# Self-attention scores of a decoder layer: narrower contractions, two PSUM banks filled in turns

## The chip, the cores and the metric

One core of one Trainium2 chip runs the whole kernel. The metric is the device time of one execution in microseconds (us).

## The reference, cut to what matters

A decoder layer with post-layernorm over 16 sequences of 112 tokens, width 256, 16 heads of 16: banded self attention (the band of 128 covers all 112 tokens, so no mask is left), cross attention over 375 context tokens with the top 32 scores per row, and a mixture of 8 experts with the top 2 taken. The change touches the first of these:

```python
qkv = jnp.einsum('btc,oc->bto', x, W_qkv)
...
scores = jnp.einsum('bhqd,bhkd->bhqk', q, k) * scale
...
attn = jax.nn.softmax(scores, axis=-1)
out = jnp.einsum('bhqk,bhkd->bhqd', attn, v)
...
x = _layernorm(x + _L0_attn_ref(x, L0_attn_W_qkv, L0_attn_W_proj, L0_attn_b_proj), axis=-1)
x = _layernorm(x + _L0_xattn_ref(x, ctx_1024, ...), axis=-1)
x = _layernorm(x + _L0_ffn_ref(x, ...), axis=-1)
```

## The kernel before, in words

All operands are fp32 and all weights stay in SBUF. The sequences go through a software pipeline written out by hand: one call of `iteration(A, B, C, D_)` on each engine works on four sequences at once, A (self attention and the projections for the cross attention), B (cross scores and top 32), C (cross output, up projections) and D_ (gates, down projections). The steps from -1 to 2 and the last three are written out; between them a hardware loop runs with two sequences to a pass. Each iteration has seven stages `s` (`PAIRS`), one per pair of score tiles of the cross attention of B.

Attention rows are (head, query) pairs: 16 heads x 112 queries = 1792 rows = 14 tiles of 128 rows, seven for each of the two chunks of 128 features. A matmul for a tile takes `qd_self`, a block-diagonal spread of the scaled queries (features x heads x queries, zero outside the head's own 16 features), as its stationary operand, and the keys `qk_s` as its moving operand (112 columns). A tile of 128 rows touches two heads only, so 32 of the 128 features it contracts over hold something other than zeros; the aligned slice that holds these 32 is 32, 64 or 128 partitions high. SP writes the eight diagonal blocks with eight DMAs (L263).

- `rows_of(t)` (L47) gives the narrowest aligned slice of 32, 64 or 128 partitions that holds a tile's heads. Before the change only `scores` (L813 on, the cross attention) uses it; there each stage fills the banks `s_ps0` and `s_ps1` with one tile each, in the order `TILE_ORDER`.
- `self_scores(A, g)` (TensorE) fills bank `g0` (g even) or `g1` (g odd) with the scores of four tiles (two for g = 3), each over all 128 partitions. In TensorE's order at s = 0 stand: gate broadcast `wbcA` (24 partitions, bf16), self scores 0, gate broadcast `wbcB`, self scores 1; then at s = 1 the transposes of cross probabilities (`probs`, L826), the cross scores of pair 2, expert down projections (L840), self scores 2 and 3, and `turn(g2, att)` (L790). At s = 2 follow `wo`, `probs`, the cross scores of pair 3, and the transposes of the self probabilities (`self_probs`, L810).
- VectorE takes the maxima of a bank (`self_max`, L674): banks 0 and 1 at s = 1, 2 and 3 at s = 2. Its other work is the top 32 of B: `MAX8` and `MATCH_REPLACE8` over 375 columns, four rounds per pair (L650 to L664).
- ScalarE takes the exponentials (`self_exp`, L449) of banks 0 and 1 at s = 1, behind its copies of the gate broadcasts, of the first transposes `t_ps` and a SiLU, and of banks 2 and 3 at s = 2.
- `may_fill` and `is_drained` make an engine wait until a bank's earlier user has emptied it. `mm` (L774) issues every plain matmul.

An fp32 matmul shows up in the trace as two weight loads and two streams; such a load with its stream is called a record here.

Of the kernel before, what the change touches and what calls it, by code (L numbers as in the profile page):

```python
# [5 lines left out]
NB, T, D = 16, 112, 256  # L6
# [4 lines left out]
P = 128  # L11
DC = D // P
# [3 lines left out]
TILES = ROWS // P  # L16
TPC = TILES // DC
# [11 lines left out]
GROUP = 4  # L29
# [6 lines left out]
G0_USES = ["qk", "sc0", "sc2", "pt0", "pt2", "pv", "aoT", "k0", "q", "v01"]  # L36
G1_USES = ["v", "sc1", "sc3", "pt1", "pt3", "ao", "proj", "k1", "x1T", "v2"]
G2_USES = ["coT", "x2T", "up0", "up2", "up4", "up6"]
TILE_ORDER = [0, 2, 4, 6, 1, 5, 3, 10, 8, 12, 7, 9, 11, 13]
Z_USES = ["pv", "co", "wo", "r1", "up1", "up3", "up5", "up7"]  # L40
Y_USES = ["logits", "wT", "wbcA", "wbcB", "y"]
# [4 lines left out]

def rows_of(t):  # L47

    first, last = P * (t % (len(TILE_ORDER) // DC)), P * (t % (len(TILE_ORDER) // DC)) + P - 1
    lo, hi = HD * (first // T), HD * (last // T) + HD  # L50
    for size in (QUAD, 2 * QUAD, P):
        if lo // size == (hi - 1) // size:
            return slice(size * (lo // size), size * (lo // size) + size)
# [22 lines left out]
def wait(eng, sem, value):  # L76

    if not isinstance(value, int) or value > 0:
        eng.wait_ge(sem, value)
# [16 lines left out]
def decoder_kernel(nc, x, xT, ctxT, wqkv, wproj, b_proj, wq, bq, wk, bk, wv, bv, wo, bo,  # L96
# [3 lines left out]
    ACT = mybir.ActivationFunctionType  # L100
    AX = mybir.AxisListType

    with ExitStack() as ctx:
        def sb(name, shape):
            return ctx.enter_context(nc.sbuf_tensor(name, shape, f32))
# [4 lines left out]
        def bank(name):  # L110
            return ctx.enter_context(nc.psum_tensor(name, [P, 512], f32))
# [22 lines left out]
        qk_s = sb("qk_s", [P, 2 * DC, T])  # L134
        v_s = sb("v_s", [T, NH * HV + SPILL])
        qd_self = sb("qd_self", [P, DC, HPC, T])
        nmax_self = sb("nmax_self", [P, TILES])
        e_self = sb("e_self", [P, TILES, T])
# [45 lines left out]
        g0, g1 = bank("g0"), bank("g1")  # L184
# [32 lines left out]
        banks = {"g0": (g0, G0_USES, g0_filled, g0_drained), "g1": (g1, G1_USES, g1_filled, g1_drained),  # L217
                 "g2": (g2, G2_USES, g2_filled, g2_drained), "z": (z_ps, Z_USES, z_filled, z_drained),
                 "y": (y_ps, Y_USES, y_filled, y_drained)}

        def may_fill(eng, which, seq, use):

            _, uses, _, drained = banks[which]
            wait(eng, drained, seq.at(len(uses), uses.index(use)))
# [14 lines left out]
        def is_drained(eng, which, seq, use):  # L239

            _, uses, _, drained = banks[which]
            eng.wait_ge(drained, seq.at(len(uses), uses.index(use) + 1))
# [159 lines left out]
        def _(act):  # L402
# [5 lines left out]
            def copy(dst, src):  # L408
                return nc.scalar.activation(dst, src, ACT.Copy)  # L409
# [27 lines left out]
            def probs_out(seq, s, j):  # L437
                t = 2 * s + j
                act.wait_ge(t_filled, seq.at(TILES, t + 1))
                first = P * TILE_ORDER[t]  # L440
                copy(pT[:, :, first:first + P],
                     t_ps[0:KC, 0:KCH * P].rearrange("p (c r) -> p c r", c=KCH)).then_inc(t_drained, 1)

            def self_exp(A, g):
                which = f"g{g % 2}"
                act.wait_ge(nmax_self_ready, A.at(4, g + 1))
                tiles = range(GROUP * g, min(TILES, GROUP * g + GROUP))
                for t in tiles:
                    last = nc.scalar.activation(e_self[:, t, :], banks[which][0][:, T * (t - tiles[0]):T * (t - tiles[0]) + T],  # L449
                                                ACT.Exp, bias=nmax_self[:, t:t + 1])  # L450
                last.then_inc(banks[which][3], 1)

            def self_probs_out(A, g):
# [313 lines left out]
        def _(pe):  # L767
# [3 lines left out]
            def mm(dst, pairs):  # L771

                for n, (a, b) in enumerate(pairs):
                    last = nc.tensor.matmul(dst, a, b, start=(n == 0), stop=(n == len(pairs) - 1))  # L774
                return last
# [5 lines left out]
            def proj_feat(dst, w, cols, xT_):  # L781

                return mm(dst, [(w[:, c, cols], xT_[:, c, :]) for c in range(DC)])

            def chunk(c):
                return slice(P * c, P * c + P)
# [7 lines left out]

                return picks[:, e:e + 1].to_broadcast([PARTS * NE, P])

            def self_scores(A, g):
                which = f"g{g % 2}"
                may_fill(pe, which, A, f"sc{g}")
                for n, t in enumerate(range(GROUP * g, min(TILES, GROUP * g + GROUP))):  # L800
                    c = t // TPC
                    lhs = qd_self[:, c, :, :].rearrange("p h t -> p (h t)")[:, P * (t % TPC):P * (t % TPC) + P]
                    last = mm(banks[which][0][:, T * n:T * n + T], [(lhs, qk_s[:, DC + c, :])])
                last.then_inc(banks[which][2], 1)

            def self_probs(A, g):
                which = f"g{g % 2}"
                may_fill(pe, which, A, f"pt{g}")
                for n, t in enumerate(range(GROUP * g, min(TILES, GROUP * g + GROUP))):
                    last = nc.tensor.transpose(banks[which][0][0:T, P * n:P * n + P], e_self[:, t, :], ident[:, :])  # L810
                last.then_inc(banks[which][2], 1)

            def scores(seq, s):  # L813
                for j in range(2):
                    wait(pe, s_drained[j], seq.at(PAIRS, s))
                for j in range(2):
                    t = TILE_ORDER[2 * s + j]
                    c, rows = t // TPC, rows_of(t)
# [37 lines left out]
            def pv(C, heads):  # L856
                def chunks(h):
                    first = [HV * (NH * c + h) for c in range(KCH)]
                    return [(vx[C.par][:, first[c]:first[c] + QUAD], pT[:, c, T * h:T * h + T]) for c in range(KCH)]
                return attend(z_ps, heads, chunks)  # L860
# [23 lines left out]
            def gates(D_, use):  # L884

                first = 0 if use == "wbcA" else NE // 2
                may_fill(pe, "y", D_, use)
                for e in range(NE // 2):
                    last = mm(y_ps[:, T * e:T * e + T], [(pick(first + e), partsT[:, :])])
                last.then_inc(y_filled, 1)  # L890
# [6 lines left out]
            def iteration(A, B, C, D_):  # L897
                for s in range(PAIRS):

                    if s == 0:  # L900
                        if A:
                            pe.wait_ge(x_in, A.at(32, 32))
                            may_fill(pe, "g0", A, "qk")
                            for n in range(2 * DC):
                                last = proj_feat(g0[:, T * n:T * n + T], wqkv_s, chunk(n), x0T)
# [37 lines left out]
                    if s == 5:  # L943
                        if C:
                            up(C, 3)
                        if A:
                            is_drained(pe, "g1", A, "x1T")
                            may_fill(pe, "g0", A, "q")
                            for c in range(DC):
                                last = proj_feat(g0[:, T * c:T * c + T], wq_s, chunk(c), x1T)  # L950
# [37 lines left out]
                    if s == 0:  # L988
                        if D_:
                            pe.wait_ge(gate_split, D_.at(2 * PARTS - 1, 2 * PARTS - 1))  # L990
                            may_fill(pe, "y", D_, "wT")
                            nc.tensor.transpose(y_ps[0:NE, 0:T], gate[:, :], ident[0:T, 0:T])
                            mm(y_ps[0:PARTS * NE, T:2 * T], [(gate_parts[:, :, :].rearrange("p n e -> p (n e)"), ident_b[:, :])])\
                                .then_inc(y_filled, 1)
                        if C:
                            pv(C, range(NH // 4, NH // 2))
                            pe.wait_ge(t_drained, C.at(TILES, TILES))
                            pv(C, range(NH // 2, NH)).then_inc(z_filled, 1)
                        if D_:
                            is_drained(pe, "y", D_, "wT")  # L1000
                            gates(D_, "wbcA")
                        if A:
                            pe.wait_ge(qd_self_in, A.at(DIAG, DIAG))
                            self_scores(A, 0)
                        if D_:
                            gates(D_, "wbcB")
                        if A:
                            self_scores(A, 1)
                    if s == 1:
                        if D_:  # L1010
                            down(D_, range(2, 3))
                        if A:
                            self_scores(A, 2)
                            self_scores(A, 3)
                        if C:
                            is_drained(pe, "z", C, "co")
                            may_fill(pe, "g2", C, "coT")
                            turn(g2, att).then_inc(g2_filled, 1)
                    if s == 2:
                        if A:  # L1020
                            self_probs(A, 0)
                            self_probs(A, 1)
                        if D_:
                            down(D_, range(4, 6))
                        if A:
                            self_probs(A, 2)
                            self_probs(A, 3)
                    if s == 3:
# [6 lines left out]
                        if C:  # L1035
                            is_drained(pe, "g2", C, "x2T")
                            may_fill(pe, "z", C, "r1")
                            for c in range(DC):
                                last = proj_feat(z_ps[:, T * c:T * c + T], rw1_s, chunk(c), x2T)
# [18 lines left out]
                    if s == 5:  # L1058
                        if A:
                            values(A)  # L1060
                        if C:
                            up(C, 4)
            steps(pe, iteration)


# [47 lines left out]
```

## Time and profile before

| | us |
|---|---|
| median of 3 runs | 1231.22 (1230.07 to 1234.36) |
| the profiled execution | 1235.2 |
| its span, first to last instruction | 1233.4 |

In the rows below, PE is TensorE's streams, PEld its weight loads, DVE VectorE, ACT ScalarE, POOL GpSimd. A row of a timeline gives start and length in us, engine, line, operation, output<-input, partitions x elements, type and the number of instructions merged; in brackets the idle time ahead of it and what ended that. The end of a stream is modelled, so starts are the safer numbers.

### The profile page before, as it was taken

The numbers are of one execution on the slowest core, as the hardware profiler recorded it, in microseconds if no ns is written. First come the engines' busy times: TensorE is split into PE (matmuls) and PEld (weight loads), VectorE is DVE, ScalarE is ACT, GpSimd is POOL, SyncE is SP. The second block draws the span as 40 slices with busy tenths as digits, with TensorE's granted clock in tenths as the row PEclk, the third lists the DMA queues.
The fourth block names the chain that finished last, engine by engine and source line by source line (L and its number), as shares of the span: only waits on it lengthen the run. The fifth ranks groups of instructions, "written<-read, shape, count | busy, mean of one in ns | idle before, by whom it ended". The sixth has DMA issues, their size and how long they took to land.

```text
span 1233.4 us, 26896 instructions
## 1 busy us (share of the span) xinstructions
PE 1114.0 (90%) x8452; PEld 918.2 (74%) x8452; DVE 1026.8 (83%) x3175; ACT 803.1 (65%) x1982; POOL 461.3 (37%) x710
## 2 busy tenths in 40 slices
PE   3658699999998999989998999989998999999797
PEld 2445478887887888878887878878887888877685
DVE  0389999999997999979998899979999899999410
ACT  1345577686866687666767677666867668675542
POOL 2023225344342535235342525334352434434233
PEclk8978899999998999989999999989999999989798
DMA  3052000000101010000101010010101000000000
GB/s 108 24 219 83 5 25 6 8 26 5 29 5 31 2 29 5 18 19 5 29 2 32 4 29 5 7 29 5 29 2 30 6 8 26 5 6 5 1 5 4
DMA packets 23712, 28.33 MB, mean 23 GB/s; under 512 B 14488, under 2 KB 20352, under 8 KB 23296
## 3 DMA queue, kind: packets, MB, share of 16 engines
q1 hardware_dynamic: 22240, 16.63, 5.1%
q10 hardware_dynamic: 1312, 9.73, 1.9%
q8 instruction: 81, 1.33, 0.4%
q14 instruction: 79, 0.65, 0.2%
HBM read 20.83 MB, written 1.84 MB: 18 GB/s over the span
## 4 chain that ended last, share of the span: by engine, by line
PE 66%; ACT 13%; DVE 11%; issue 7%; SPq 1%; DMA 1%; POOL 1%; ACTq 0%; DVEq 0%; POOLq 0%
PE y_ps L840 18%; PE g L774 15%; PE z_ps L774 9%; PE t_ps L826 6%; PE s_ps L774 6%; PE z_ps L852 5%; DVE topn L656 4%; DVE left L664 3%; ACT hid L471 2%; PE g L810 2%; ACT L590 2%; ACT L587 2%; ACT e_all L434 2%; PE g L852 1%; ACT kT L491 1%
## 5 line engine op out<-in xcount | busy, mean ns | idle before, releaser
L664 DVE MATCH_REPLACE8 left<-topn,left 128x375 f32<-128x375 f32 x672 | 353.3, 533 | 0.0
L656 DVE MAX8 topn<-left 128x8 f32<-128x375 f32 x672 | 344.3, 540 | 3.8
L338 POOL TENSOR_TENSOR e_all<-e_all,e_left 128x375 f32<-128x375 f32 x224 | 216.4, 987 | 116.1 <-ACT e_left L426 114.6
L840 PE MATMUL y_ps<-ew_s,hid 128*112 128x256 f32 x1024 | 240.6, 385 | 0.0
L409 ACT ACTIVATE pT<-t_ps 125x384 f32<-125x384 f32 x224 | 112.6, 503 | 147.9 <-PE t_ps L826 146.4
L840 PEld LDWEIGHTS y_ps<-ew_s,hid 128*112 128x112 f32 x1024 | 177.2, 179 | 40.1 <-issue 5.2
L650 DVE MAX8 top<-s_ps 128x8 f32<-128x375 f32 x224 | 114.4, 546 | 67.3 <-PE s_ps L774 64.3
L331 POOL TENSOR_TENSOR nmax<-top,minus_one 128x2 f32<-128x2 f32 x112 | 21.4, 191 | 396.9 <-DVE top L650 396.7
L826 PEld LDWEIGHTS t_ps<-ident,e_all 128*125 128x125 f32 x672 | 98.6, 193 | 71.4 <-issue 62.5
L357 POOL TENSOR_TENSOR hid<-hid,gate_bc 128x448 f32<-128x448 f32 x128 | 141.1, 1135 | 26.5 <-ACT gate_bc L409 26.5
L826 PE MATMUL t_ps<-ident,e_all 128*125 128x128 f32 x672 | 123.4, 294 | 20.7 <-ACT pT L409 18.4
L774 PE MATMUL z_ps<-x2T,ew_s 128*128 128x112 f32 x1024 | 134.3, 287 | 4.7 <-ACT hid L462 4.7
L434 ACT ACTIVATE e_all<-s_ps,nmax 128x375 f32<-128x375 f32 x224 | 117.4, 581 | 26.5 <-DVE left L660 26.2
L774 PEld LDWEIGHTS z_ps<-x2T,ew_s 128*128 128x128 f32 x1024 | 127.7, 203 | 5.4 <-ACT hid L462 5.4
L426 ACT ACTIVATE e_left<-left,nmax 128x375 f32<-128x375 f32 x224 | 124.7, 615 | 7.0 <-DVE left L664 7.0
L774 PEld LDWEIGHTS g<-x2T,ew_s 128*128 128x128 f32 x1024 | 123.6, 195 | 4.3
L774 PE MATMUL g<-x2T,ew_s 128*128 128x112 f32 x1024 | 126.1, 277 | 0.0
L660 DVE MATCH_REPLACE8 left<-top,s_ps 128x375 f32<-128x375 f32 x224 | 118.8, 537 | 0.0
L774 PE MATMUL s_ps<-kT,qd 32*128 32x375 f32 (+2 forms) x448 | 112.9, 536 | 3.4 <-DMA qd<-attT 3.4
L462 ACT ACTIVATE hid<-z_ps,eb_s 128x112 f32<-128x112 f32 x256 | 71.4, 388 | 39.2 <-PE z_ps L774 39.2
L462 ACT ACTIVATE hid<-g,eb_s 128x112 f32<-128x112 f32 x256 | 70.0, 366 | 28.0 <-PE g L774 27.9
L774 PE MATMUL g<-qk_s,qd_self 128*128 128x112 f32 x448 | 64.7, 295 | 16.8 <-DMA qd_self<-qk_s 15.2
(128 smaller groups left out, 1536.2 us busy)
## 6 DMA issues: line engine op xcount, KB each, us to landing
ew_s<-in_ew ACTq DMA_DIRECT2D x2, 4096.0 KB
ctxT_s<-in_ctxT SPq DMA_DIRECT2D x16, 375.0 KB, 3.6
qd_self<-qk_s SPq DMA_DIRECT2D x128, 14.0 KB, 1.8
qd<-attT SPq DMA_DIRECT2D x128, 14.0 KB, 1.8
x<-in_x SPq DMA_DIRECT2D x16, 112.0 KB, 2.1
x0T<-in_xT SPq DMA_DIRECT2D x16, 112.0 KB, 2.2
out_x<-xo SPq DMA_DIRECT2D x16, 112.0 KB, 1.9
wqkv_s<-in_wqkv SPq DMA_DIRECT2D x1, 768.0 KB, 4.9
```

Source lines behind the costliest of these rows:

```text
L338: nc.gpsimd.tensor_tensor(e_all[p][:, j, :], e_all[p][:, j, :], e_left[:, j, :], ALU.subtract)\
L357: nc.gpsimd.tensor_tensor(hid[:, e, :, :], hid[:, e, :, :], gate_bc[:, e, :].unsqueeze(1).to_broadcast([P, HC, T]), ALU.mult)\
L426: nc.scalar.activation(e_left[:, j, :], left[p][:, j, :], ACT.Exp, bias=nmax[p][:, j:j + 1])\
L434: nc.scalar.activation(e_all[p][:, j, :], s_ps[j][:, 0:NK], ACT.Exp, bias=nmax[p][:, j:j + 1])\
L462: last = nc.scalar.activation(hid[:, e, c, :], banks[which][0][:, T * c:T * c + T], ACT.Identity, bias=eb1_s[:, e, c:c + 1])
L650: nc.vector.max(top1[p][:, j, :], s_ps[j][:, 0:NK]).then_inc(max_ready, 1)
L656: found[j] = step(nc.vector.max(topn[:, j, :], left[p][:, j, :]))
L660: nc.vector.match_replace(left[p][:, j, :], top1[p][:, j, :], s_ps[j][:, 0:NK], LOWEST)\
L664: ins = nc.vector.match_replace(left[p][:, j, :], topn[:, j, :], left[p][:, j, :], LOWEST)
L774: last = nc.tensor.matmul(dst, a, b, start=(n == 0), stop=(n == len(pairs) - 1))
L826: last = nc.tensor.transpose(t_ps[0:KC, P * c:P * c + P], e_all[(seq.par + s) % 2][:, j, KC * c:KC * c + KC], ident[:, :])
L840: last = nc.tensor.matmul(y_ps[0:T, 0:D], hid[:, e, c, :], ew2_s[:, e, c, :], start=False, stop=(e == NE - 1 and c == HC - 1))
```

## The change

The self scores are taken tile by tile in a new order, `SELF_ORDER`, and each contracts only over `rows_of(t)`. Banks `g0` and `g1` are filled together, one tile into the one, one into the other. A half is eight places of the order (six in the second): half 0 has the tiles 0 | 2, 7 | 9 (32 partitions each), 1 | 5, 8 | 12 (64 each); half 1 has 4 | 6, 11 | 13 (32 each) and then 3 and 10 (128 each) into `g0`. Half 0 stands between the two gate broadcasts, half 1 where self scores 2 and 3 stood. `self_exp` puts each tile back in its place. Since a tile of the old first group can now lie in the last bank, the transposes of the self probabilities wait for the last exponentials.

```diff
+SELF_ORDER = [0, 7, 1, 8, 2, 9, 5, 12, 4, 11, 3, 10, 6, 13]
...
             def self_exp(A, g):
                 which = f"g{g % 2}"
                 act.wait_ge(nmax_self_ready, A.at(4, g + 1))
-                tiles = range(GROUP * g, min(TILES, GROUP * g + GROUP))
-                for t in tiles:
-                    last = nc.scalar.activation(e_self[:, t, :], banks[which][0][:, T * (t - tiles[0]):T * (t - tiles[0]) + T],
-                                                ACT.Exp, bias=nmax_self[:, t:t + 1])
+                for n, at in enumerate(range(GROUP * g, min(TILES, GROUP * g + GROUP))):
+                    last = nc.scalar.activation(e_self[:, SELF_ORDER[at], :], banks[which][0][:, T * n:T * n + T],
+                                                ACT.Exp, bias=nmax_self[:, at:at + 1])
                 last.then_inc(banks[which][3], 1)
...
-            def self_scores(A, g):
-                which = f"g{g % 2}"
-                may_fill(pe, which, A, f"sc{g}")
-                for n, t in enumerate(range(GROUP * g, min(TILES, GROUP * g + GROUP))):
-                    c = t // TPC
-                    lhs = qd_self[:, c, :, :].rearrange("p h t -> p (h t)")[:, P * (t % TPC):P * (t % TPC) + P]
-                    last = mm(banks[which][0][:, T * n:T * n + T], [(lhs, qk_s[:, DC + c, :])])
-                last.then_inc(banks[which][2], 1)
+            def self_scores(A, half):
+
+                may_fill(pe, "g0", A, f"sc{2 * half}")
+                may_fill(pe, "g1", A, f"sc{2 * half + 1}")
+                for n in range(GROUP):
+                    for which, at in (("g0", 2 * half * GROUP + n), ("g1", (2 * half + 1) * GROUP + n)):
+                        if at >= TILES:
+                            continue
+                        t = SELF_ORDER[at]
+                        c, rows = t // TPC, rows_of(t)
+                        lhs = qd_self[rows, c, :, :].rearrange("p h t -> p (h t)")[:, P * (t % TPC):P * (t % TPC) + P]
+                        ins = mm(banks[which][0][:, T * n:T * n + T], [(lhs, qk_s[rows, DC + c, :])])
+                        if at in (2 * half * GROUP + GROUP - 1, min(TILES, (2 * half + 2) * GROUP) - 1):
+                            ins.then_inc(banks[which][2], 1)
...
                             self_scores(A, 0)
                         if D_:
                             gates(D_, "wbcB")
+                    if s == 1:
+                        if D_:
+                            down(D_, range(2, 3))
                         if A:
                             self_scores(A, 1)
-                    if s == 1:
-                        if D_:
-                            down(D_, range(2, 3))
-                        if A:
-                            self_scores(A, 2)
-                            self_scores(A, 3)
...
                     if s == 2:
                         if A:
+                            is_drained(pe, "g1", A, "sc3")
                             self_probs(A, 0)
                             self_probs(A, 1)
```

## Rows read from the trace of the kernel before

**Rows 1.** The page, busy time and share of the span by engine.

```profile
PE 1114.0 (90%) x8452; PEld 918.2 (74%) x8452; DVE 1026.8 (83%) x3175; ACT 803.1 (65%) x1982; POOL 461.3 (37%) x710
```

**Rows 2.** VectorE's waits, 205 to 1060 us: us in total, times, longest.

```profile
DVE top L650 <- PE s_ps L774: 46.2, 37, 4.7
```

**Rows 3.** Timeline of VectorE, first cross maximum of s = 3, three of 13.

```profile
211.93 0.56 DVE L650 MAX8 top<-s_ps 128x8 f32<-128x375 f32 x1 [1.25 <-PE s_ps L774]
...
628.30 1.19 DVE L650 MAX8 top<-s_ps 128x8 f32<-128x375 f32 x2 [1.25 <-PE s_ps L774]
...
1051.07 0.56 DVE L650 MAX8 top<-s_ps 128x8 f32<-128x375 f32 x1 [1.25 <-PE s_ps L774]
```

**Rows 4.** The chain of waits, one iteration: start, us, what.

```profile
623.12 1.32 PE g L774 x12
...
627.56 1.26 PE s_ps L774 x4
```

**Rows 5.** Timeline of TensorE's weight loads around the self scores of s = 0.

```profile
612.25 0.21 PEld L774 LDWEIGHTS y_ps<-partsT,picks 24*128 24x128 bf16 x4 [0.17 <-issue]
612.55 0.97 PEld L774 LDWEIGHTS g<-qk_s,qd_self 128*128 128x128 f32 x8
613.62 0.21 PEld L774 LDWEIGHTS y_ps<-partsT,picks 24*128 24x128 bf16 x4
613.92 0.97 PEld L774 LDWEIGHTS g<-qk_s,qd_self 128*128 128x128 f32 x8
614.81 0.41 PEld L826 LDWEIGHTS t_ps<-ident,e_all 128*125 128x125 f32 x3
```

**Rows 6.** Timeline of TensorE's streams, behind those scores and at s = 1.

```profile
614.91 0.51 PE L826 MATMUL t_ps<-ident,e_all 128*125 128x128 f32 x3
...
622.96 1.49 PE L774 MATMUL g<-qk_s,qd_self 128*128 128x112 f32 x12
624.28 0.36 PE L790 MATMUL g<-ident,att 112*128 112x112 f32 x2
```

**Rows 7.** Timeline of TensorE: two loads at full height, in a pair; four streams.

```profile
612.55 0.30 PEld L774 LDWEIGHTS g<-qk_s,qd_self 128*128 128x128 f32 x2
...
615.34 0.19 PEld L774 LDWEIGHTS s_ps<-kT,qd 64*128 64x128 f32 x2
...
615.34 0.90 PE L774 MATMUL s_ps<-kT,qd 64*128 64x375 f32 x4
...
627.40 1.43 PE L774 MATMUL s_ps<-kT,qd 128*128 128x375 f32 x4
```

**Rows 8.** Timeline of TensorE, self attention's product with v.

```profile
635.79 0.97 PE L852 MATMUL g<-pT_self,v_s 112*32 112x112 f32 x32
```

**Rows 9.** Timeline of TensorE's weight loads: 24 columns in bf16, then 32 in fp32.

```profile
609.08 0.09 PEld L774 LDWEIGHTS y_ps<-ident_b,gate_parts 112*24 112x24 bf16 x1 [0.21 <-issue]
609.10 0.16 PEld L852 LDWEIGHTS z_ps<-pT,vx 125*32 125x32 f32 x2
```

**Rows 10.** Timelines of ScalarE and of the weight loads at s = 1.

```profile
620.26 2.07 ACT L449 ACTIVATE e_self<-g,nmax_self 128x112 f32<-128x112 f32 x8
...
622.75 1.52 PEld L774 LDWEIGHTS g<-qk_s,qd_self 128*128 128x128 f32 x12
```

**Rows 11.** Timeline of the first pass, 25 to 57 us.

```profile
29.75 2.58 PEld L774 LDWEIGHTS g<-qk_s,qd_self 128*128 128x128 f32 x12 [0.40 <-ACT e_self L449]
30.32 1.09 ACT L449 ACTIVATE e_self<-g,nmax_self 128x112 f32<-128x112 f32 x4 [0.62 <-DVE nmax_self L674]
...
32.50 1.58 ACT L449 ACTIVATE e_self<-g,nmax_self 128x112 f32<-128x112 f32 x6 [1.09 <-DVE nmax_self L674]
33.64 0.90 PEld L810 LDWEIGHTS g<-ident,e_self 128*112 128x112 f32 x8 [1.30 <-ACT e_self L449]
...
55.57 1.01 DVE L650 MAX8 top<-s_ps 128x8 f32<-128x375 f32 x2 [10.64 <-PE s_ps L774]
```

**Rows 12.** Timeline of VectorE in the second pass.

```profile
71.59 0.62 DVE L674 TENSOR_REDUCE nmax_self<-g 128x4 f32<-128x448 f32 x1 [1.08 <-PE g L774]
```

More of the change, by code:

```diff
@@ L47, in rows_of @@
 def rows_of(t):
-    first, last = P * (t % (len(TILE_ORDER) // DC)), P * (t % (len(TILE_ORDER) // DC)) + P - 1
+    first = P * (t % (len(TILE_ORDER) // DC))
+    last = first + P - 1
     lo, hi = HD * (first // T), HD * (last // T) + HD
@@ L1006, in iteration @@
                             gates(D_, "wbcB")
-                        if A:
-                            self_scores(A, 1)
                     if s == 1:
@@ L1012, in iteration @@
                         if A:
-                            self_scores(A, 2)
-                            self_scores(A, 3)
+                            self_scores(A, 1)
                         if C:
```

## The prediction

> **What bounds the kernel now.** I began with the page. TensorE is busy for 90% of the span and VectorE for 83%: two engines near full, so neither share says which one sets the end [rows 1]. The next view was VectorE's waits between 205 and 1060 us, the steady part. There it sits idle almost only for one thing: the cross scores (`s_ps`), 37 times, 46.2 us in all [rows 2]. VectorE is thus the pace, and TensorE costs time wherever it is late with a cross score. VectorE's timeline shows where. One such wait returns in each sequence, at its fourth pair of tiles (s = 3), and is 1.25 us every time, 13 times from 211.93 to 1051.07 [rows 3]. From the first to the last are 12 iterations, so one takes (1051.07 - 211.93) / 12 = 69.93 us. The chain of waits then tells what TensorE does just before: the last self scores, twelve records from 623.12, and after other matmuls the cross scores at 627.56 for which VectorE waits until 628.30 [rows 3, 4]. All self scores (s = 0 and s = 1) lie ahead of that wait on TensorE's queue. A microsecond taken out of them is one out of the wait, up to 1.25.
>
> **The self scores now.** TensorE does each fp32 matmul as two records (load, stream), so the 14 tiles are 28 records. At s = 0 the weight loads start at 612.25 (first gate broadcast, 4 records), 612.55 (8 records of scores), 613.62 (second broadcast), 613.92 (8 records), 614.81 (the transposes that follow) [rows 5]. The second eight take 614.81 - 613.92 = 0.89, 0.11 a record, and what follows has the same shape of 128 rows. The first eight take 613.62 - 612.55 = 1.07: going over to the 24 rows of the broadcast costs 1.07 - 0.89 = 0.18. A change of row height is thus **0.18 us**. At s = 1, between matmuls of 128 (and 112) rows, twelve records take 624.28 - 622.96 = 1.32, 0.11 each, with no such cost [rows 6].
>
> **What a pair of narrow tiles costs.** The kernel has such pairs already, in the cross scores. With full rows the second load starts 0.11 after the first (two loads in 0.30, one being 0.19); in a pair of 64 rows two loads together take 0.19, so they run side by side. The streams too: four records of 375 columns take 1.43 at full height, some (1.43 - 0.19) / 4 = 0.31 each, and 0.90 in a pair [rows 7]. There a pair stands alone. That several follow each other on the same partitions and keep it up is shown by the self attention's own product with v: 32 records of 112 columns on four strips in 0.97, where one after the other at 0.11 would be 3.5 [rows 8]. I take 0.11 us for a step of two records.
>
> **Half 0 (s = 0).** Eight tiles become two pairs of 32 rows, a change of height, two pairs of 64 rows. From the first broadcast's load to the first transpose stand 614.91 - 612.25 = 2.66 now [rows 5, 6]. After: broadcast, 4 x 0.11 + 0.18, 4 x 0.11 + 0.18, broadcast with its change 0.30, then 0.11 for the transposes' load, which nothing hides any longer. For the first broadcast I have two values: 0.30, as now, if 24 rows to 32 is a change, or 0.17 (four short records) if it is none. The nearest row is a bf16 load of 24 columns at 609.08 with an fp32 load of 32 columns behind it at 609.10, no pause between [rows 9]; I take none. Sum 0.17 + 0.62 + 0.62 + 0.30 + 0.11 = 1.82, **0.84 less**; with the other value 0.71 less.
>
> **Half 1 (s = 1).** Two pairs of 32 rows, then tiles 3 and 10 at full height. It gains 4 steps (0.44) and pays for two changes, 0.20 going in (the load was hidden behind the expert matmul's stream) and 0.18 coming out. 0.20 + 0.44 + 0.18 + 0.44 = 1.26 against 1.32: 0.06 less. So **nearly the whole gain is in half 0**: 0.7 to 0.9 a sequence, I take 0.8.
>
> **New waits, and the queues.** Half 1 now needs both banks empty before its first pair. Now ScalarE ends the eight exponentials at 620.26 + 2.07 = 622.33, and the load is issued at 622.75 [rows 10]: 0.42 to spare. Both move together: those exponentials stand on ScalarE's queue behind its copy of the first `t_ps`, which TensorE fills right behind half 0. If ScalarE did not move, half the gain would go here (0.84 - 0.42). Behind that wait stand, on TensorE, the transposes of `att` and expert matmuls. The added wait ahead of the self transposes (s = 2) is for exponentials that end over 2 us before. VectorE's four maxima stay where they are, their banks full no later. SP, POOL and the DMAs issue the same in the same order; their work lies beside. Bias, order lists and `rows_of` cost nothing: the count of instructions is that of before, but for one semaphore wait. What is late next is the same cross score, by 1.25 - 0.8 = 0.45.
>
> **The start.** In the first pass nothing runs beside. Half 1 starts at 29.75 behind the first four exponentials; now it must see the second four as well, which end at 30.32 + 1.09 = 31.41, or some 0.4 earlier: 1.3 to 1.7 later. The transposes start at 33.64; they would also wait for the last two exponentials (32.50 + 1.58 = 34.08), 0.45 more. VectorE's first cross maximum hangs on all that, having waited 10.64 us [rows 11]. I take +1.8. In the next pass the second maximum waits 1.08 for the second bank, which will be full with the first [rows 12]: -0.9. Net +0.9.
>
> **Sum.** 13 x 0.8 = 10.4, less 0.9: 9.5 us less. The profiled execution took 1235.2 us (span 1233.4, 1.8 around it), so 1225.7 by its own time; it lay 4.0 above the median of 1231.2, which gives **1221.7 us**. With 0.65 to 0.9 a sequence and a start of 0 to +2: 6.5 to 11.7, 1219.5 to 1224.7.
>
> **Rivals.** (a) *The loads of successive pairs don't hide.* In the cross pair the second load on a strip must lie under the first stream for four records to take 0.90 [rows 7], which speaks against it. If it held, a step would be 0.11 + 0.10 (112/375 of 0.31), half 0 would take 0.17 + 2 x (0.84 + 0.18) + 0.30 + 0.11 = 2.62, and nothing is gained: about 1231, with the start 1232. The Trainium skill (TensorE: Matmul & The Clock Gate, Packing small matmuls) has a weight load overlap a running matmul only where the row group differs. By that rule the time would be this rival's; the records of the 128-row scores, 0.11 apart with loads of 0.19, are against it. (b) *Something else holds the s = 3 score*, so that the gain is hidden: for it, three engines feed that point; against it, its 1.25 repeats, and the chain of waits stays on TensorE from the self scores to that score [rows 3, 4]. 1231 as well. (c) *ScalarE doesn't move*: 13 x 0.42 - 0.9 = 4.6 less, 1226.6. (d) *More than counted*: the whole wait of 1.25 goes, 13 x 1.25 = 16.3, 1215 to 1216; it needs half 0 in 1.4, which no row gives. (e) **Slower**: the two banks in turns don't run side by side, so that 28 records stay 28 steps of 0.11 with the changes of half 1 on top, 0.38 a sequence at that same wait: 13 x 0.38 + 1.8 = 6.7 more, 1238. It decides as soon as loads start 0.11 apart within a pair; the cross pairs speak against it.
>
> **Chances.** Forecast 0.70; (a) and (b) together 0.12; (c) 0.08; (d) 0.05; (e) 0.05. About 0.3% (3.7 us) can be told from no change: faster is below 1227.5 and holds forecast, (c) and (d), 0.83; same 0.12; slower 0.05. The range goes from 1216.5, where (d) begins, to 1228.5, past (c); outside stay (e), most of (a) and (b), part of (d).
>
> **What would show it.** Right: loads of `qd_self` in twos, 0.01 apart; the first transposes of s = 1 some 0.8 earlier after the first gate broadcast; half 1 about as long as now; the s = 3 wait near 0.45 in 13 sequences; iterations of 69.1 us; VectorE's first maximum 1 to 2 us later. Wrong: a step in a pair nearer 0.2, a pause of TensorE ahead of half 1, or the s = 3 wait still 1.25.

## The result, and the profile after

The change makes the kernel faster, by less than forecast: a median of 1226.32 us (1220.97 to 1234.01, 20 runs) against 1230.14 (1227.53 to 1235.92, 20 runs), ratio 0.9964 with a 95% interval of 0.9947 to 0.9981. By the ratio that is 4.4 us, between 2.3 and 6.5, where 9.5 were forecast; the medians stand 3.8 apart. The profiled execution took 1223.5 us, its span 1221.7. TensorE's busy time by the page fell by 10.5 us [rows 1], VectorE's not at all:

```profile
PE 1103.5 (90%) x8452; PEld 899.4 (74%) x8452; DVE 1026.8 (84%) x3175; ACT 805.0 (66%) x1982; POOL 460.8 (38%) x710
```

VectorE's waits from 205 to 1060 us, in the order of [rows 2]:

```profile
DVE top L651 <- PE s_ps L775: 36.5, 38, 5.1
```

The wait of the fourth stage, two of 13, in VectorE's timeline:

```profile
215.33 1.16 DVE L651 MAX8 top<-s_ps 128x8 f32<-128x375 f32 x2 [0.34 <-PE s_ps L775]
...
625.98 1.19 DVE L651 MAX8 top<-s_ps 128x8 f32<-128x375 f32 x2 [0.34 <-PE s_ps L775]
```

1.25 [rows 3] has become 0.34, so TensorE comes to that score 0.91 earlier in each sequence. The weight loads of s = 0, to be read beside [rows 5]:

```profile
610.84 0.21 PEld L775 LDWEIGHTS y_ps<-partsT,picks 24*128 24x128 bf16 x4 [0.17 <-issue]
610.95 1.20 PEld L775 LDWEIGHTS g<-qk_s,qd_self 32*128 32x128 f32 x16
612.26 0.21 PEld L775 LDWEIGHTS y_ps<-partsT,picks 24*128 24x128 bf16 x4
612.56 0.40 PEld L833 LDWEIGHTS t_ps<-ident,e_all 128*125 128x125 f32 x3
```

From the first broadcast to the transposes it was 614.81 - 612.25 = 2.56 and is 612.56 - 610.84 = 1.72, with 0.11 behind it for a load that nothing hides any more. The scores' first load starts while the broadcast is still at its loads (610.95, the broadcast's last until 611.05): no change of height there. And half 1 in the chain of waits, beside [rows 4]:

```profile
620.87 1.26 PE g L775 x12
...
625.24 1.26 PE s_ps L775 x4
```

1.32 has become 1.26. So the steady part went as worked out. The start did not. The first pass, beside [rows 11]:

```profile
31.31 0.95 PEld L775 LDWEIGHTS g<-qk_s,qd_self 32*128 32x128 f32 x8 [3.14 <-issue]
...
35.99 1.54 PEld L817 LDWEIGHTS g<-ident,e_self 128*112 128x112 f32 x8 [2.60 <-ACT e_self L450]
...
61.27 1.01 DVE L651 MAX8 top<-s_ps 128x8 f32<-128x375 f32 x2 [11.14 <-PE s_ps L775]
```

VectorE's first cross maximum is 61.27 - 55.57 = 5.70 late. The busy times of ten-microsecond stretches (from:to, length, then each engine's busy time and number of instructions, the granted clock as a share of 2.4 GHz, DMA) say why, first those of before, then those of after:

```profile
20.00:30.00 10.00, 4.00 (x17) 3.73 (x18) 0.96 (x2) 1.09 (x4) 0.00 (x0) 0.60 0.06 12
30.00:40.00 10.00, 7.06 (x66) 5.49 (x66) 2.09 (x6) 5.17 (x15) 0.00 (x0) 0.89 0.00 0
40.00:50.00 10.00, 7.29 (x32) 5.02 (x33) 1.77 (x6) 2.46 (x6) 1.47 (x3) 1.00 0.01 3
```

```profile
20.00:30.00 10.00, 2.33 (x16) 1.86 (x16) 1.16 (x2) 0.88 (x4) 0.00 (x0) 0.56 0.06 12
30.00:40.00 10.00, 6.33 (x29) 5.26 (x30) 0.92 (x2) 4.84 (x15) 0.00 (x0) 0.50 0.00 0
40.00:50.00 10.00, 7.56 (x52) 4.65 (x51) 2.42 (x7) 1.47 (x3) 0.75 (x2) 0.75 0.01 2
```

TensorE is busy for 2.33 us instead of 4.00 from 20 to 30, waits 3 us ahead of half 1, and then works at the lower level (1.2 GHz, 0.50) through the whole of 30 to 40 and half of the next stretch. Four records that the change does not touch show the price of that level, first before, then after:

```profile
35.74 1.03 PE L774 MATMUL z_ps<-wo_s,bv_s 128*112 128x256 f32 x4
```

```profile
39.10 1.91 PE L775 MATMUL z_ps<-wo_s,bv_s 128*112 128x256 f32 x4
```

Between the two profiled executions the span divides so, by the starts of VectorE's first maximum of a sequence:

| stretch | before | after | difference |
|---|---|---|---|
| start to the first maximum | 55.57 | 61.27 | +5.70 |
| two sequences | 126.91 | 125.64 | -1.27 |
| 13 sequences | 906.86 | 895.65 | -11.21 |
| the rest | 144.1 | 139.1 | -5.0 |

The last row goes with the clock and not with the self scores: in the profiles of this document it is 144 to 146 us where the granted clock over it is 0.89, and 139 to 141 where that clock is 0.92 or 0.93, and variants of the changed kernel show both. The times of either kernel fall into a lower and an upper group, with 10 of the changed kernel's 20 in the upper one (from 1227.9; 6 of 12 when repeated) but only 5 of 20 of the kernel before (from 1234.3; about 15 of 55 when repeated), so that the medians stand 3.8 apart where the first three rows give 6.8 and the means of the lower groups 6.9. Whether the change itself makes the longer rest more frequent stayed open.

### The profile page after: what moved, and what is told of

Same layout as the page of the kernel before. It is cut to its first block, busy times and chain, and to the rows that moved or that the text cites. A ratio compares the mean times of both kernels' runs of the same rounds, so it can differ in the third digit from the quotient of the medians.

```text
span 1221.7 us, 26940 instructions
## 1 busy us (share of the span) xinstructions
PE 1103.5 (90%) x8452; PEld 899.4 (74%) x8452; DVE 1026.8 (84%) x3175; ACT 805.0 (66%) x1982; POOL 460.8 (38%) x710
## 4 chain that ended last, share of the span: by engine, by line
PE 61%; ACT 11%; DVE 10%; issue 7%; ACTq 0%; DVEq 0%; POOLq 0%; POOL 0%
PE y_ps L847 18%; PE g L775 11%; PE z_ps L775 8%; PE t_ps L833 6%; PE s_ps L775 6%; PE z_ps L859 5%; DVE topn L657 3%; DVE left L665 3%; ACT hid L472 2%; PE g L817 2%; ACT L591 2%; ACT L588 2%; ACT e_all L436 1%; DVE left L661 1%; ACT kT L492 1%
## 5 line engine op out<-in xcount | busy, mean ns | idle before, releaser
L450 ACT ACTIVATE e_self<-g,nmax_self 128x112 f32<-128x112 f32 x224 | 58.4, 367 | 29.2 <-DVE nmax_self L675 29.0
```

## The experiments

Twelve runs, of the changed kernel and of variants of it, in three sets and one single run. The kernel before ran beside each set, with medians of 1230.15, 1231.35 and 1230.91. The starts come first, since several runs are read from them (us of the first pass: first transpose of the self probabilities, first product with v, first transpose of x1, VectorE's first cross maximum; from the timelines):

| kernel | transposes | product with v | x1 | maximum |
|---|---|---|---|---|
| before | 33.64 | 37.28 | 45.63 | 55.57 |
| changed | 35.99 | 41.53 | 51.34 | 61.27 |
| changed, again | 36.02 | 41.56 | 51.40 | 61.33 |
| first sequence as before | 33.63 | 37.27 | 47.31 | 57.95 |
| the same, again | 33.86 | 37.49 | 45.85 | 55.77 |
| full height | 37.22 | 42.55 | 50.90 | 61.56 |
| half 0 alone | 34.83 | 40.37 | 50.31 | 60.23 |
| pairs of 64 first | 35.52 | 40.85 | 49.20 | 59.85 |
| changed, with fillers | 34.69 | 38.32 | 49.57 | 60.23 |
| without the added wait | 35.81 | 40.37 | 48.72 | 58.65 |
| first as before, with fillers | 32.44 | 36.71 | 45.06 | 56.10 |

**The first sequence as before.**

```diff
             def self_scores(A, half):
+                if is_first(A):
+                    bank_by_bank(A, half)
+                    return
...
-                            is_drained(pe, "g1", A, "sc3")
+                            if not is_first(A):
+                                is_drained(pe, "g1", A, "sc3")
```

> The first sequence alone fills its banks as before (one bank after the other, all 128 partitions, no added wait); every later sequence as in the changed kernel. Theory 1 (the steady gain of 0.91 us a sequence is partly given back at the start: the first pass runs alone, its new waits stretch it and TensorE stays at the lower clock there): VectorE's first cross maximum back at 55 to 57 us instead of 61.3, the wait ahead of the s = 3 score still 0.34, and the median 3 to 6 us below the changed kernel's 1226.3, so 1220 to 1223. Theory 2 (the start is not what eats the gain, stretches at the lower clock later on do): first maximum earlier, but the median stays at 1225 to 1227.

Median 1222.53 us (8 runs), ratio 0.9933 (0.9903 to 0.9963). The s = 3 wait stays at 0.34. Up to the product with v the first pass is that of before to 0.01 us. The first maximum still came 0.95 beyond the range I had given, for the clock, which in this profile dipped in 40 to 50:

```profile
30.00:40.00 10.00, 6.91 (x67) 5.13 (x66) 2.44 (x6) 5.28 (x16) 0.00 (x0) 0.94 0.00 0
40.00:50.00 10.00, 7.30 (x25) 4.46 (x25) 1.76 (x6) 2.46 (x6) 1.48 (x3) 0.83 0.01 2
```

Run again, beside the changed kernel on the same chip:

> The changed kernel once more, on the same chip and in the same rounds as the next one. Theory 1: median 1223 to 1228; the profile again shows the s = 3 wait at 0.34, a first cross maximum at 59 to 62 with the lower clock from about 21 to 40 us, and a tail after the last sequence's first maximum of 139 (runs near 1222) or 144 to 146 (runs near 1229).

> The kernel with the first sequence restored once more, beside the changed kernel. Theory 1: median 2 to 5 us below the changed kernel's of the same call. Rival (the earlier difference was the share of executions with the long tail): within 1.5 us of it.

1226.07 (12 runs, ratio 0.9961, 0.9934 to 0.9987) for the changed kernel; 1220.41 (6 runs, ratio 0.9905, 0.9876 to 0.9934) with the first sequence restored, 5.7 less. The changed kernel's first maximum was at 61.33, its rest 139.0; with the first sequence restored 55.77, and a rest of 145.5 (that execution took 1224.37, the slowest of its six). No dip this time:

```profile
30.00:40.00 10.00, 7.11 (x66) 5.53 (x66) 2.03 (x5) 5.16 (x15) 0.00 (x0) 0.90 0.00 0
40.00:50.00 10.00, 7.07 (x31) 4.83 (x32) 1.94 (x7) 2.46 (x6) 1.48 (x3) 1.00 0.01 3
```

So the first sequence alone gives back 3.8 to 5.7 us by the medians, the second figure somewhat above the 2 to 5 expected. The medians mix long and short rests, but the profiles agree without them: up to the first maximum of the last sequence the changed kernel takes 1082.6 and 1082.8 us, and with the first sequence restored 1078.9 and 1077.1, which is 3.7 and 5.7 less. Theory 1 holds. This version's median is below that of the kernel before in both sets, and below the changed kernel's where the two ran side by side.

**Full height.**

```diff
-                        c, rows = t // TPC, rows_of(t)
+                        c, rows = t // TPC, slice(0, P)
```

> Order, waits and banks filled in turns as in the changed kernel, but every matmul over all 128 partitions. Theory 1 (the gain is two narrow tiles running side by side): loads again 0.11 us apart, half 0 takes 16 steps in one go (1.78) and saves at most two changes of height (0.1 to 0.2), the s = 3 wait is 1.05 to 1.3, and with the late start the median is 2 to 5 us above that of before. Rival (the gain is the order: both banks in one stretch, one change of height less): the s = 3 wait near 0.4 and a median near the changed kernel's.

Median 1236.37 us (12 runs), ratio 1.0044 (1.0018 to 1.0071): slower than before by 5.4, a little beyond the 2 to 5 expected. VectorE's waits of one sequence:

```profile
279.80 0.92 DVE L675 TENSOR_REDUCE nmax_self<-g 128x4 f32<-128x448 f32 x2 [0.20 <-PE g L775]
...
283.61 0.56 DVE L651 MAX8 top<-s_ps 128x8 f32<-128x375 f32 x1 [0.96 <-PE s_ps L775]
```

The wait fell only to 0.96, just below the range expected, and 0.20 of that moved to a new one, for the third bank of self scores, which in this order is full only at the end of half 1. Together 1.16 against 1.25: order and turns are worth about 0.1 of the 0.91. The rest, some 0.8, is two narrow tiles side by side. With the loss at the start uncovered, the change without them would be a loss.

**Half 0 alone.**

```diff
             def self_scores(A, half):
+                if half == 1:
+                    bank_by_bank(A, half)
+                    return
```

> Half 0 as in the changed kernel; half 1 (s = 1) bank after bank, each behind its own bank's exponentials, over all 128 partitions, in the new order of tiles. Theory 1 (half 1 gains only some 0.06 us, nearly all is in half 0): the s = 3 wait at 0.35 to 0.45, half 1 about 1.32 long, and a median within 2 us of the changed kernel's, below it if the first pass gains from the earlier half 1. Rival (half 1 gives 0.3 us or more): wait of 0.6 to 0.7 and a median 3 to 4 us above the changed kernel's.

Median 1226.01 us (12 runs), ratio 0.9965 (0.9949 to 0.9982). A wait of 0.40 to 0.42 in each of the 13:

```profile
627.52 1.19 DVE L651 MAX8 top<-s_ps 128x8 f32<-128x375 f32 x2 [0.41 <-PE s_ps L775]
```

Half 1 is worth 0.41 - 0.34 = 0.07 a sequence, against 0.06 worked out. In the first pass its two banks now wait each for its own exponentials alone: the transposes start 1.16 earlier than in the changed kernel and the maximum comes 1.04 earlier. So half 1 as the change has it, waiting for both banks, accounts for about half of the 2.35 by which the change delays those transposes.

**The pairs of 64 first.**

```diff
-SELF_ORDER = [0, 7, 1, 8, 2, 9, 5, 12, ...
+SELF_ORDER = [1, 8, 0, 7, 5, 12, 2, 9, ...
```

> Half 0 with its pairs of 64 rows ahead of its pairs of 32; all else as in the changed kernel. Theory 1 (from the 24 rows of the broadcast to 32 there is no change of height, and from 32 rows back to the broadcast none either, so that the order of the two only moves the free passage from the front to the back): the s = 3 wait stays at 0.30 to 0.40. Rival (a bf16 to fp32 passage is free only in one direction, or the change of height at the front is hidden): it moves by 0.1 or more, to 0.45 or 0.2.

One execution, 1228.89 us with a rest of 145.4. The wait moved by 0.03 only, so the passage between 24 rows and 32 is free in either direction; the one from the first broadcast to 64 rows takes the 0.30 of a change of height (loads at 611.10 and 611.40):

```profile
626.27 1.19 DVE L651 MAX8 top<-s_ps 128x8 f32<-128x375 f32 x2 [0.37 <-PE s_ps L775]
```

**Without the added wait.**

```diff
-                            is_drained(pe, "g1", A, "sc3")
                             self_probs(A, 0)
```

> The changed kernel without the added wait ahead of the first transposes of the self probabilities (what they read lies in the first three groups of exponentials, which their bank's own wait covers already). Theory 1: in the steady part nothing (that wait ends 1.6 us early), s = 3 wait 0.34; in the first pass the transposes start 0.4 to 0.6 earlier; the median within 1.5 us of the changed kernel's. Rival: the semaphore wait costs by itself in each sequence: the s = 4 wait of 0.42 falls.

Median 1225.02 us (8 runs), ratio 0.9954 (0.9937 to 0.9971). Steady waits unchanged (0.34, 0.42). In the first pass the transposes started 0.44 before the last exponential's end instead of 0.05 behind it, but only 0.18 earlier in the pass (expected 0.4 to 0.6), since half 1 itself began 0.31 later. The first maximum came 2.6 earlier, most of it not from the wait: the granted clock was back at full for 40 to 50.

```profile
30.00:40.00 10.00, 6.37 (x30) 5.03 (x30) 1.03 (x3) 5.14 (x17) 0.00 (x0) 0.56 0.00 0
40.00:50.00 10.00, 6.51 (x56) 4.13 (x57) 2.44 (x8) 2.40 (x5) 1.47 (x3) 1.00 0.01 2
```

The wait can be left out. The first four transposes take the tiles 0 to 3, at places 0, 2, 4 and 10 of the order, none of them in the last group. Tile 6, which is, is taken by the second four, and the bank that these write must be drained of the last scores anyway.

**Fillers in the first pass.** Matmuls of the identity keep TensorE busy where it waits.

```diff
+            def fill(A, n):
+                if is_first(A):
+                    for _ in range(n):
+                        nc.tensor.matmul(y_ps[:, 0:P], ident[:, :], ident[:, :], start=True, stop=True)
...
+                            fill(A, 30)
                             pe.wait_ge(qd_self_in, A.at(DIAG, DIAG))
...
+                            fill(A, 10)
                             self_scores(A, 1)
...
+                            fill(A, 8)
                             is_drained(pe, "g1", A, "sc3")
```

> The changed kernel with 48 extra matmuls (identity by identity into a bank that is not yet in use) on TensorE in the first pass: 30 ahead of half 0, 10 ahead of half 1, 8 ahead of the transposes of the self probabilities. Theory 1 with the clock as the larger part: granted clock from 30 to 40 us near 1.0 instead of 0.5, first cross maximum at 57 to 59 instead of 61.3, median 2 to 4 us below the changed kernel's. If the added waits are the larger part: the clock is up, but the first maximum stays within 1 us of 61.3.

Median 1223.09 us (6 runs), ratio 0.9923 (0.9894 to 0.9953), 3.2 below the changed kernel. The first maximum, at 60.23, came only 1.04 earlier, which fits neither branch:

```profile
20.00:30.00 10.00, 10.00 (x92) 9.66 (x91) 1.16 (x2) 1.38 (x6) 0.00 (x0) 1.00 0.06 13
30.00:40.00 10.00, 7.57 (x84) 6.05 (x83) 1.34 (x3) 4.97 (x15) 0.00 (x0) 1.00 0.00 0
40.00:50.00 10.00, 7.95 (x20) 4.47 (x20) 2.12 (x7) 1.51 (x4) 1.48 (x3) 0.66 0.00 0
```

A busy TensorE does keep the clock up from 20 to 40. From transposes to the product with v it now takes 38.32 - 34.69 = 3.63, as before (3.64), where the changed kernel took 5.54. But the clock then falls behind the last fillers, in the long key projections, and most of the 3.21 gained at the product with v is lost again. Where the median's 3.2 come from this profile does not show: it is the slowest of the six (1229.99, a rest of 145.6), and up to the last sequence's first maximum it takes 1082.6, as the changed kernel does.

**First sequence as before, with fillers.** 26 ahead of half 0, 2 or 3 at six later waits, 12 ahead of the first cross scores.

```diff
+                            fill(A, 26)
                             pe.wait_ge(qd_self_in, A.at(DIAG, DIAG))
...
+                            fill(A, 2)
                             self_pv(A)
...
+                        fill(A, 12)
                         pe.wait_ge(qd_in, A.at(DIAG, DIAG))
```

> The first sequence as before (as in the experiment with the first sequence restored) and extra matmuls (identity by identity into a bank not yet in use) where TensorE waits in the first pass: 26 ahead of half 0, 2 or 3 at each of six waits behind it, 12 while the DMAs for the cross scores land. Theory 1 (what is left of the loss at the start is the lower clock): granted clock near 1.0 from 20 to 50 us, first cross maximum at 53 to 55, median 2 to 5 us below the experiment with the first sequence restored alone. Rival (the lower clock only moves to the second pass): first maximum earlier, median the same within 1.5 us.

Median 1222.6 us (6 runs), ratio 0.9926 (0.9902 to 0.995): the rival, by the time. The granted clock is full from 20 to 50, yet the first maximum comes at 56.10, not at 53 to 55 (57.95 and 55.77 without fillers), and there is nothing left of it in the time. The two sequences behind it took 128.20 us, where they took 125.27 and 125.23 without fillers; from 150.3 to 157.1 the granted clock was 0.50 here and 1.00 there.

```profile
20.00:30.00 10.00, 8.58 (x72) 8.21 (x71) 1.25 (x2) 1.96 (x9) 0.00 (x0) 1.00 0.06 13
30.00:40.00 10.00, 7.82 (x80) 6.05 (x79) 2.03 (x5) 4.46 (x13) 0.00 (x0) 1.00 0.00 0
40.00:50.00 10.00, 9.00 (x47) 6.88 (x47) 1.45 (x5) 2.71 (x7) 1.48 (x3) 1.00 0.02 4
```

**Narrow, but not in turns.** The tiles of one bank one after the other.

```diff
-                for n in range(GROUP):
-                    for which, at in (("g0", 2 * half * GROUP + n), ("g1", (2 * half + 1) * GROUP + n)):
+                for which, g in (("g0", 2 * half), ("g1", 2 * half + 1)):
+                    for n, at in enumerate(range(GROUP * g, min(TILES, GROUP * g + GROUP))):
```

> Narrow matmuls in the new order of tiles, but one bank after the other: the tiles 0, 7, 1, 8 into the first bank, then 2, 9, 5, 12 into the second, and so on. Successive tiles then stand on the same or overlapping partitions. Theory 1 (the gain is that two tiles on different partitions run side by side, which needs the turns): half 0 takes about as many steps as before, 15 to 16 of 0.11, plus the changes of height; the s = 3 wait is 1.0 to 1.6 and the median is at or above that of before. Rival (TensorE looks far enough ahead, or narrow tiles are cheaper by themselves): the s = 3 wait below 0.7.

Median 1293.07 us (4 runs), ratio 1.0506 (1.0472 to 1.054): 62 us slower. The s = 3 wait is 1.64, just beyond theory 1's range, and half 0 the 16 steps expected (0.11 each, 0.30 at each of three changes of height; loads over 2.39 us). At this wait theory 1 costs some 5 us. Most of the rest is the clock. A sequence's loads, then the stretch behind them:

```profile
647.95 2.39 PEld L775 LDWEIGHTS g<-qk_s,qd_self 32*128 32x128 f32 x16
```

```profile
648.00:650.50 2.50, 2.50 (x21) 2.07 (x18) 2.50 (x8) 0.98 (x2) 1.62 (x2) 1.00 0.00 0
650.50:651.70 1.20, 1.20 (x11) 0.87 (x11) 1.20 (x4) 0.84 (x2) 1.20 (x2) 1.00 0.00 0
651.70:658.60 6.90, 6.90 (x20) 4.16 (x17) 6.83 (x22) 6.51 (x12) 1.78 (x3) 0.51 0.01 4
```

TensorE has no idle time here, and still the granted clock falls to its lower level for some 7 us. It does so behind half 0 in 11 of the 13 sequences; in the changed kernel in none. In each of the 11 VectorE then waits over 3.7 us for self scores:

```profile
663.58 1.02 DVE L675 TENSOR_REDUCE nmax_self<-g 128x4 f32<-128x448 f32 x2 [3.75 <-PE g L775]
```

Two runs were made to find the reason. They contract every narrow tile over the same low partitions, so there is no change of height inside half 0 (the scores are sums over wrong partitions):

```diff
-                        c, rows = t // TPC, rows_of(t)
+                        c = t // TPC
+                        rows = slice(0, 64) if rows_of(t) != slice(0, P) else slice(0, P)
```

> As the experiment without turns, but every narrow tile contracts over partitions 0 to 63, whichever its own are (so the scores are sums over the wrong partitions; the amount of work is what counts). All of half 0 then has one height and one place: 16 steps of 0.11 and no change inside. Theory A (the granted clock fell there because TensorE streams through part of its rows for over 2 us): it falls again in most sequences, for some 6.8 us, and the span is 1260 to 1300. Theory B (it fell because of the four pauses at changes of height): it stays at full in s = 0 and s = 1, the s = 3 wait is about 1.2, and the time is 1230 to 1240.

> As the run over partitions 0 to 63, with partitions 0 to 31 for every narrow tile (again sums over the wrong partitions). Half 0 then has one height of 32 and no change inside. Theory A (the granted clock fell in the run without turns because of streams over 32 rows): it falls to half in s = 1 of most sequences and the time is 1260 to 1300. Theory B (it fell because of the changes of height between the banks' tiles): it stays at full there, and the time is 1235 to 1250, near the run over 64.

One execution each: 1245.29 us over 64 partitions, 1246.9 over 32; both missed theory A's range, and the first theory B's. Behind half 0 the granted clock never fell over 64 partitions, and in two of the 13 sequences over 32, one of which is the second row here:

```profile
626.00:634.00 8.00, 8.00 (x40) 5.76 (x41) 7.93 (x25) 7.94 (x16) 2.67 (x5) 1.00 0.01 3
```

```profile
620.00:627.00 7.00, 7.00 (x24) 4.06 (x21) 6.97 (x21) 6.70 (x11) 3.49 (x5) 0.55 0.01 4
```

The s = 3 wait was 1.63 to 1.67 in both, where about 1.2 was expected over 64. So 32 rows without any change of height in half 0 brought the fall twice, and with three such changes it came nearly always. These runs differ from the one without turns in the partitions used as well, so that it takes the changes of height is not shown, and the cause stays open. One strip's loads, meanwhile, follow each other 0.11 apart in single file too:

```profile
623.14 1.86 PEld L775 LDWEIGHTS g<-qk_s,qd_self 64*128 64x128 f32 x16
```

## Why the prediction was right in the middle and wrong at the start

- **What bounds the kernel: right.** VectorE's busy time didn't move, TensorE's matmuls before the s = 3 score got shorter, and the time followed that wait. VectorE's next wait of that view, 12.8 us ahead of `step_zero`, has no term in the working; it became 10.9.
- **Half 0 and half 1: right.** 1.72 + 0.11 = 1.83 where 1.82 was worked out, 1.26 where 1.26 was; the free passage from 24 rows to 32, chosen between two values, was the better one. A step of two records is 0.11 us, for several pairs in a row as well. That was argued from a looser case than the text says: the records of [rows 8] stand side by side in strips of 32 columns, each over all 112 rows, and not in strips of rows. Rival (a) is settled: a load takes 0.19, and one strip's loads start 0.11 apart while it streams. By the Trainium skill (TensorE: Matmul & The Clock Gate, Packing small matmuls) a load overlaps running matmuls only where the row group, its strip of rows, differs. The trace does not agree, and the measurement decides.
- **The steady gain: a little small.** 0.91 a sequence instead of 0.8, since I rounded 0.84 + 0.06 down. 13 x 0.91 = 11.8; the 13 sequences became 11.2 shorter.
- **New waits in the steady part: right.** Half 1 found its banks empty: by the timelines ScalarE's eight exponentials ended 0.72 ahead of its first load (0.42 before).
- **The failed step is the term "the start", +0.9 net.** It measured +5.70 - 1.27 = +4.4 by the profiles. The second pass gave 1.07 of the 1.27 where 0.9 was forecast. The new waits up to the transposes cost 2.35, of which I had 1.8. Most of what was missing is behind them: 1.90 more until the product with v and 1.46 more until the transposes of x1, in work that the change does not touch, while the granted clock was at 0.50 and 0.75 where it had been at 0.89 and 1.00. The sum counted waits and held no term for the clock; the four records above take 1.91 for 1.03, and with fillers 1.03 again. Restoring the first sequence, and nothing else, brought the medians down by 3.8 and 5.7 us, and the profiles without their rest by 3.7 and 5.7. That TensorE's idle time is what lowers the clock there is supported by the fillers, which hold it at 1.00 to 40 us; of the new waits, half 1's is about half of the 2.35, and what the rest owes to the last exponentials and what to the clock was not taken apart.
- **The time fits less well than its range.** The sum's own bounds were 1219.5 to 1224.7, and 1226.32 lies above them; it is inside the range only since that was drawn on past rival (c). It is near the 1226.6 of (c) by chance: there ScalarE does not move, and it did.
- **The profile's own time misled about the sum.** The execution before lay 4 us above its median, the one after 3 below; the difference of spans, 11.7, flatters the change. The forecast was built on rows, so it did not inherit that; the medians inherit the other half, how often the rest is long.
- **Rival (e), slower**, named the right condition: without two tiles side by side the change loses 5.4 us (full height). Its price was drawn from more changes of height, which the full-height run has not; there the loss is that of the start. Without turns the s = 3 wait is 0.39 above that of before, where (e) had 0.38, but the loss is 62, most of it from a clock effect that no rival of mine held.

## What to carry to other kernels

A narrower contraction on TensorE pays only as two tiles at once on different partitions and into different banks; what is then to be counted is every change of height (0.18 us here, none between 24 rows and 32) and the load that no longer hides. Where a software pipeline starts with one sequence alone, cost a new wait there by itself: it is paid once, but nothing covers it, and the idle TensorE can slow the work behind it too. Here a special case for the first sequence is worth as much as the change's whole measured gain.

## What the runs showed of the hardware that was not expected

- The granted clock can fall with TensorE fully busy: behind 2.4 us of matmuls of 32 and 64 rows in single file it went to 0.51 for some 7 us, in 11 of 13 sequences, at some 4 us each (13 sequences took 959.5 us instead of 906.9, of which the s = 3 wait is 5.1). The same tiles in pairs never did this in the steady part.
- Keeping TensorE busy raised the clock from 0.50 to 1.00 in one stretch of the first pass and saw it at 0.66 in the next, where without fillers it had been 0.75; the gain at the first maximum was 1.04 us.
- In pairs of 32 rows behind the broadcast the two loads stand 0.05 us apart, not 0.01 as in the pairs of 64. Behind other tiles, in half 1 and in the run with the pairs of 64 first, pairs of 32 rows stand 0.01 apart too, so it comes with the broadcast; why is not shown. It costs nothing, as a step still takes 0.11.
